# A fused attention and FFN stack on eight cores: the column norm by a ones product, Ln and Exp

**Profiler page.** The page is one execution under the profiler, slowest core; times in us unless marked ns, Lnnn a source line. Parts: engine busy times, 40 slices in busy tenths (PEclk is TensorE's granted clock), DMA queues, the critical chain, the costliest instruction groups (busy, mean ns, idle before and its releaser), DMA issues. The chain is left out here.

```text
span 1364.2 us, 19506 instructions; the slowest of 8 cores (1344.7 to 1364.2 us)
## 1 busy us (share of the span) xinstructions
PE 1284.8 (94%) x6442; PEld 965.0 (71%) x6442; DVE 1132.9 (83%) x1547; ACT 956.1 (70%) x1674; POOL 1000.3 (73%) x768
## 2 busy tenths in 40 slices
PE   4899999999999999999999999999989489988899
PEld 2577777777777777777777777777668266665787
DVE  4999999999999999999999999999863477867521
ACT  4588788778788778878788778877764356766400
POOL 2589999999999999999999999999884133225300
PEclk9999999999999999999999999999999699987788
DMA  4766655555565445555556455555911510136301
GB/s 129 149 135 152 161 124 132 128 124 127 110 135 128 108 109 112 126 130 124 113 125 134 113 109 108 126 128 111 221 44 43 163 66 17 39 108 209 108 24 39
DMA packets 166760, 156.57 MB, mean 115 GB/s; under 512 B 11906, under 2 KB 145860, under 8 KB 165380
## 3 DMA queue, kind: packets, MB, share of 16 engines
q1 hardware_dynamic: 166660, 155.33, 48.1%
HBM read 78.74 MB, written 9.44 MB: 65 GB/s over the span
## 5 line engine op out<-in xcount | busy, mean ns | idle before, releaser
L676 POOL TENSOR_TENSOR a_q_T_lo<-a_q_T_raw,a_q_T_hi 128x512 fp32r<-128x512 f32 x256 | 329.4, 1287 | 52.9 <-ACT a_q_T_raw L989 52.9
L759 PE MATMUL a_qT_and_c<-a_k_expT,a_ctxT 128*128 128x512 f32 x512 | 265.5, 600 | 3.5 <-issue 2.9
L668 POOL TENSOR_TENSOR a_q_sm<-a_q_sm,a_q_inv 128x1024 f32<-128x1024 f32 x128 | 243.9, 1905 | 8.0 <-DVE a_q_inv L1153 8.0
L988 ACT CAST a_q_T_hi<-a_qT_and_c 128x512 fp32r<-128x512 f32 x256 | 150.0, 586 | 94.6 <-PE a_qT_and_c L767 91.8
L767 PEld LDWEIGHTS a_qT_and_c<-a_ident,a_q_sm 128*128 128x128 f32 x1024 | 125.8, 144 | 67.0 <-issue 57.8
L974 ACT ACTIVATE a_k_exp<-a_k_bank,a_k_neg 128x1024 f32<-128x1024 f32 x126 | 141.5, 1123 | 42.9 <-DVE a_k_neg L1129 42.9
L1129 DVE TENSOR_REDUCE a_k_neg<-a_k_bank 128x1 f32<-128x1024 f32 x126 | 150.2, 1192 | 19.1 <-PE a_k_bank L95 19.1
L1149 DVE TENSOR_REDUCE a_q_sum<-a_q_sm 128x16 f32<-128x1024 f32 x128 | 153.8, 1201 | 13.1 <-ACT a_q_sm L979 13.1
L1143 DVE TENSOR_TENSOR a_q_sm<-a_q_wide,a_q_neg 128x1024 f32<-128x1024 f32 x128 | 156.7, 1224 | 4.4
L1140 DVE TENSOR_REDUCE a_q_neg<-a_q_wide 128x16 f32<-128x1024 f32 x128 | 150.6, 1176 | 10.4 <-PE a_q_wide L95 10.4
L767 PE MATMUL a_qT_and_c<-a_ident,a_q_sm 128*128 128x128 f32 x1024 | 155.6, 275 | 2.0 <-ACT a_q_T_raw L989 2.0
(11 more groups left out here) (287 smaller groups left out, 2935.5 us busy)
## 6 DMA issues: line engine op xcount, KB each, us to landing
a_k_expT<-a_k_blocks SPq DMA_DIRECT2D x512, 128.0 KB, 3.2
a_ctx_raw<-in_ctx_dram SPq DMA_DIRECT2D x32, 512.0 KB, 7.3
a_x<-in_x_dram SPq DMA_DIRECT2D x32, 512.0 KB, 6.4
a_ctxT<-in_ctx_T_dram SPq DMA_DIRECT2D x32, 512.0 KB, 4.7
b_wq_raw<-in_L_xattn_Wq_dram SPq DMA_DIRECT2D x8, 512.0 KB, 10.0
wo_raw<-in_L_xattn_Wo_dram SPq DMA_DIRECT2D x4, 1024.0 KB, 11.8
sign_raw<-in_L_ffn_sign_dram SPq DMA_DIRECT2D x4, 1024.0 KB, 13.4
x_scratch<-a_o SPq DMA_DIRECT2D x4, 512.0 KB, 2.8
```

The costliest lines, as they stand in the source:

```text
L668: nc.gpsimd.tensor_tensor(sm, sm, q_inv[n % 2][:, :].unsqueeze(2).to_broadcast([P, 2 * H0, D0]), ALU.mult).then_inc(q_normed, 1)
L676: nc.gpsimd.tensor_tensor(lo, raw, hi.bitcast(F32), ALU.subtract).then_inc(q_low, 1)
L759: nc.tensor.matmul(c_bank[:, :], ctxT[i % 2][:, m], k_expT[i % 2][:, m], start=(m == 0), stop=(m == KT - 1)).then_inc(c_step, 1)
```

**Timings so far.**

- time, median of 3 runs: 1358.47 us
- lowest and highest run: 1357.17, 1362.16 us
- the profiled execution (its slowest core, 4; the profile gives its span as its time): 1364.2 us
- spans of the eight cores in it: 1344.7 to 1364.2 us
- busy: TensorE, VectorE, ScalarE, GpSimd: 94%, 83%, 70%, 73% of the span

**Task.**

```python
qh = jnp.einsum('bcn,oc->bon', q, Wq).reshape(b, HEADS, DIM_HEAD, -1)   # 8 heads of 64
kh = jnp.einsum('bcn,oc->bon', k, Wk).reshape(b, HEADS, DIM_HEAD, -1)
vh = jnp.einsum('bcn,oc->bon', v, Wv).reshape(b, HEADS, DIM_HEAD, -1)
qh = jax.nn.softmax(qh, axis=-2) * SCALE                                # SCALE = 1/8
kh = jax.nn.softmax(kh, axis=-1)
context = jnp.einsum('bhdn,bhen->bhde', kh, vh)
out = jnp.einsum('bhde,bhdn->bhen', context, qh).reshape(b, HIDDEN, -1)
out = jnp.einsum('bcn,oc->bon', out, Wo) + bo[None, :, None]            # 128 x 1024 per batch
norm = jnp.maximum(jnp.sqrt(jnp.sum(out * out, axis=1, keepdims=True)), 1e-12)
return out / norm * g * np.sqrt(DIM)                                    # DIM = 128
...
x = x + _L0_xattn_ref(_layernorm(x, axis=-1), ctx_4096, ctx_4096, ...)
x = x + _L0_ffn_ref(_layernorm(x, axis=-1), ...)
x = x + _L1_xattn_ref(_layernorm(x, axis=-1), ctx_4096, ctx_4096, ...)
x = x + _L1_ffn_ref(_layernorm(x, axis=-1), ...)
```

**Patch.** The norm's sums go onto all partitions at once: a 128x128 matrix of ones is the weight and half a row of squares (512 columns) moves through, twice per batch. ScalarE takes Ln of the sums in PSUM and then Exp of -0.5 times that. The column sums, the floor on VectorE, the power on GpSimd and the eight transposes go. The gain (times the root of 128, times 256 as a shift against the floor) is put into ScalarE's pass that adds the bias; VectorE bounds the inverse root and multiplies. The factor 1/8 moves from the inverse key sums of each batch into the combined weights, once. A batch has 64 ticks in place of 32, and all pieces are placed anew. A padding tile keeps the addresses behind it where they were.

```diff
--- before.py
+++ after.py
@@ -44,6 +44,7 @@
 WO_LOW_AT = {4: (0,), 5: (1,), 6: (2,), 7: (3,), 8: (4, 5), 9: (6, 7)}
 WO_USED_AT = {6: (0,), 7: (1,), 8: (2, 3), 9: (4, 5, 6, 7)}
 FFN_KEPT = 44 * 1024 // 4
+NORM_SHIFT = 256.0
 GELU_C = 0.7978845608028654
 GELU_A = 0.044715
 
@@ -104,35 +105,36 @@
 
 
 
-TICKS = 4
+TICKS = 8
 TILE, PAIR, BATCH = TICKS, 2 * TICKS, KT * TICKS
 EVERY = {"norm_q": PAIR, "low_q": TILE, "turn_q": TILE, "add_to_c": TILE, "make_q": PAIR, "copy_q": TILE, "exp_q": PAIR, "invert_sum": PAIR, "less_max": PAIR}
 
 
 AT = {
...
-    "row_scale": -22, "norm_q": 6, "add_x": 76, "inverse_norm": 55, "low_q": 14, "low_xn": -17, "low_ctx": -68,
...
-    "make_out1": 50, "make_out0": 43, "turn_q": 13, "mix_heads": 34, "make_k3": -35, "add_to_c": 3, "make_k1": -50,
-    "spread_norms1": 67, "spread_norms0": 63, "make_k0": -57, "make_k2": -44, "make_q": -7, "sum_squares": 56,
...
+    "mix_heads": 59, "make_k3": -80, "add_to_c": -5, "make_k1": -117, "make_k0": -128, "make_k2": -96, "make_q": -25,
+    "sum_squares0": 105, "sum_squares1": 118, "make_vo": -511, "turn_first": 233, "up_first": 304,
...
+    "make_routes": 103, "make_slot_values": 116, "make_route": 421, "take_out0": 80, "log_norm0": 101,
+    "log_norm1": 116, "invert_norm0": 104, "invert_norm1": 140, "exp_k1": -111, "high_ctx": -175, "scale_mix": 54,
...
 }
 QUAD = 32
@@ -398,7 +400,7 @@
         ones = sb("ones", [P, P])
         bo, g = sb("bo", [P, 1]), sb("g", [P, 1])
         vo = sb("vo", [P, H0, P])
-        g_scaled = sb("g_scaled", [P, 1])
+        gain = sb("gain", [P, 2])
         consts = sb("consts", [P, 3])
         minus_half = sb("minus_half", [P, KT])
         carrier = sb("carrier", [P, 1])
@@ -416,11 +418,11 @@
         q_T = [landing(f"q_T{half}", [P, KT // 2, T0, P]) for half in range(2)]
         c_sb = sb("c_sb", [P, HD0])
         mix_hl = landing("mix_hl", [P, T0, P])
-        sq, n_max, n_inv = sb("sq", [P, DM]), sb("n_max", [P, KT]), sb("n_inv", [P, KT])
+        sq = sb("sq", [P, DM])
         x1_stats = sb("x1_stats", [P, 2, 6])
 
 
-        wide_weights_end = sb("wide_weights_end", [P, 8])
+        wide_weights_end = sb("wide_weights_end", [P, 23])
         f.z, f.zt, f.left = f.beneath(("z", [P, UH], F32), ("zt", [P, UH], F32), ("left", [P, SLOTS], F32))
         wqT = landing("wqT", [P, HD0])
         (wr_and_wrT, f.row0, f.row1, f.tiny, f.gate, f.esum, f.peak, f.top, f.mixT, f.picked, f.pickedT,
@@ -483,7 +485,7 @@
         xn_made, xn_low = sem("xn_made"), sem("xn_low")
         k_inverted, c_copied, mix_ready, mix_scaled, mix_split = (
             sem(n) for n in ("k_inverted", "c_copied", "mix_ready", "mix_scaled", "mix_split"))
-        mix_high, x1_seen, k_summed = sem("mix_high"), sem("x1_seen"), sem("k_summed")
+        mix_high, x1_seen = sem("mix_high"), sem("x1_seen")
 
         k_ready, k_maxed, k_exped, k_turned = sem("k_ready"), sem("k_maxed"), sem("k_exped"), sem("k_turned")
         k_shuffled = ring("k_shuffled", 2)
@@ -493,8 +495,8 @@
                              "q_stored", "q_low"))
         c_step = sem("c_step")
 
-        out_made, o_taken, n_ready, n_floored, n_powed, n_spread, o_scaled, x1_made = (
-            sem(n) for n in ("out_made", "o_taken", "n_ready", "n_floored", "n_powed", "n_spread", "o_scaled", "x1_made"))
+        out_made, o_taken, sq_summed, n_logged, n_inverted, o_scaled, x1_made = (
+            sem(n) for n in ("out_made", "o_taken", "sq_summed", "n_logged", "n_inverted", "o_scaled", "x1_made"))
         block = ctx.enter_context(nc.Block())
 
         LAST = B - 1
@@ -637,7 +639,9 @@
 
             def scale_gain():
                 pool.wait_ge(vo_loaded, 16 * 4)
-                nc.gpsimd.tensor_scalar(g_scaled[:, :], g[:, :], float(P) ** 0.5, None, ALU.mult).then_inc(s_gain, 1)
+                nc.gpsimd.tensor_scalar(gain[:, 0:1], g[:, :], float(P) ** 0.5 * NORM_SHIFT, None, ALU.mult).then_inc(s_gain, 1)
+                pool.wait_ge(s_gain, 1)
+                nc.gpsimd.tensor_tensor(gain[:, 1:2], gain[:, 0:1], bo[:, :], ALU.mult).then_inc(s_gain, 1)
 
             def low_ctx(i):
                 done(pool, ctx_high, i)
@@ -680,11 +684,6 @@
                 hi, lo, raw = (part[:, :, :] for part in mix_hl)
                 nc.gpsimd.tensor_tensor(lo, raw, hi.bitcast(F32), ALU.subtract).then_inc(mix_split, 1)
 
-            def inverse_norm(i):
-                done(pool, n_floored, i)
-                done(pool, n_spread, 2 * i - 1)
-                nc.gpsimd.tensor_tensor(n_inv[:, :], n_max[:, :], minus_half[:, :], ALU.pow).then_inc(n_powed, 1)
-
             add_h = ffn_on_pool(nc, pool, f)
 
             def add_first():
@@ -702,7 +701,7 @@
 
             def step(u):
                 issue(u, ("row_scale", row_scale), ("norm_q", norm_q), ("add_x", add_x),
-                      ("inverse_norm", inverse_norm), ("low_q", low_q), ("low_xn", low_xn), ("low_ctx", low_ctx),
+                      ("low_q", low_q), ("low_xn", low_xn), ("low_ctx", low_ctx),
                       ("low_mix", low_mix))
                 issue_once(u, 0, ("scale_gain", scale_gain))
                 issue_once(u, LAST, ("add_first", add_first), ("own_scale", own_scale))
@@ -828,7 +827,7 @@
 
                     pe.wait_ge(s_vo, 2)
                 done(pe, c_copied, i)
-                done(pe, o_scaled, 2 * (i - 1))
+                done(pe, n_logged, 2 * (i - 1) + 1)
                 for h in range(H0):
                     lo = D0 * (h % 2)
                     mm = nc.tensor.matmul(o_bank[0][lo:lo + D0, (h // 2) * P:(h // 2 + 1) * P],
@@ -839,35 +838,24 @@
                 done(pe, q_low, KT * i + (half + 1) * (KT // 2) - 1)
                 if half == 0:
                     done(pe, mix_split, i)
-                    done(pe, o_scaled, 2 * (i - 1) + 1)
+                    done(pe, n_logged, 2 * (i - 1))
                 out = o_bank[1 - half][:, :].rearrange("p (a n) -> p a n", n=P)
                 for t in range(T0):
                     mm = product(nc, out, [m[:, t] for m in mix_hl[0:2]], [m[:, :, t] for m in q_T[half][0:2]],
                                  t == 0, t == T0 - 1)
                 mm.then_inc(out_made, 1)
 
-            def sum_squares(i):
-
-                done(pe, o_taken, 2 * i + 1)
-                for t in range(KT):
-                    mm = nc.tensor.matmul(o_bank[1][:, t:t + 1], sq[:, t * P:(t + 1) * P], ones[:, 0:1], start=True, stop=True)
-                mm.then_inc(n_ready, 1)
-
-            def spread_norms(i, half):
-
-                done(pe, n_powed, i)
-                for t in range(KT // 2):
-                    at = half * (KT // 2) + t
-                    mm = nc.tensor.transpose(o_bank[half][:, t * P:(t + 1) * P], n_inv[:, at:at + 1].to_broadcast([P, P]),
-                                             ident[:, :])
-                mm.then_inc(n_spread, 1)
+            def sum_squares(i, half):
+
+                done(pe, o_taken, 2 * i + half)
+                nc.tensor.matmul(o_bank[1 - half][:, :], ones[:, :], sq[:, half * HALF:(half + 1) * HALF], start=True,
+                                 stop=True).then_inc(sq_summed, 1)
 
             def step(u):
                 issue(u, ("make_out1", make_out, 1), ("make_out0", make_out, 0), ("turn_q", turn_q),
                       ("mix_heads", mix_heads), ("make_k3", make_k, 3), ("add_to_c", add_to_c),
-                      ("make_k1", make_k, 1), ("spread_norms1", spread_norms, 1),
-                      ("spread_norms0", spread_norms, 0), ("make_k0", make_k, 0), ("make_k2", make_k, 2),
-                      ("make_q", make_q_pair), ("sum_squares", sum_squares))
+                      ("make_k1", make_k, 1), ("sum_squares0", sum_squares, 0), ("sum_squares1", sum_squares, 1),
+                      ("make_k0", make_k, 0), ("make_k2", make_k, 2), ("make_q", make_q_pair))
                 issue_once(u, 0, ("make_vo", make_vo))
                 issue_once(u, LAST, ("turn_first", turn_first), ("up_first", up_first),
                            ("turn_first_query", turn_first_query), ("score_first", score_first),
@@ -1008,27 +996,38 @@
 
             def take_out(i, half):
                 done(act, out_made, 2 * i + half)
+                done(act, o_scaled, 2 * (i - 1) + half)
                 if i == 0 and half == 0:
-                    act.wait_ge(vo_loaded, 16 * 4)
+                    act.wait_ge(s_gain, 2)
                 if half == 0:
-                    done(act, n_ready, i - 1)
-
                     done(act, x1_seen, 2 * (i - 2) + 1)
                     if 0 <= i - 2 < OWN:
                         landed(act, x1_stored, i - 2)
                 nc.scalar.activation(sq[:, half * HALF:(half + 1) * HALF], o_bank[1 - half][:, :], ACT.Square, bias=bo[:, :])
                 nc.scalar.activation(o_sb[i % 2][:, half * HALF:(half + 1) * HALF], o_bank[1 - half][:, :], ACT.Identity,
-                                     bias=bo[:, :]).then_inc(o_taken, 1)
```

(70 more changed lines are left out.)

**Estimate beforehand.** TensorE was taken to set the pace in the first attention, at 30.77 us per batch. 1358.5 - 27.5 (lighter TensorE) + 2 (waits, a table load or two) = 1333 us, range 1323 to 1350.

**Effect.** Slower: a run takes 9.0% more time than it did.

The changed kernel took 1486.62 us (median of 5 runs, the kernel before 1358.47 us). Two of the five runs fell in a slower state of the chip (1545.86 and 1556.84 us), and the ratio comes from the other three (1480.36 to 1486.62 us): 1.0902, 95% interval 1.0859 to 1.0945.

The account below looks back on a forecast made before the run.

Parts of the forecast that it names:

- a lighter TensorE: Per-batch work of TensorE in the first attention: 0.86 us less per batch, 27.5 us in 32 batches.
- waits of the new order: New order of the pieces puts some waits back on TensorE; 2 us given to that and a table load or two.
- The strongest way to slower: In the loop, Ln served from another table than Exp: four switches per batch, ScalarE 32.4 us, about 1410 us; 7%.
- ScalarE's sum: ScalarE's work per batch: from 24.6 us to 27.3 with four added passes, or 32.4 with four table switches.
- The other way that I named: A bad order, TensorE waiting for the logarithm before the next heads' product, could eat the gain; no chance of its own.
- VectorE gets further from the bound: In the first attention, VectorE, at 95% busy, loses a floor and a small multiply; no time was given.
- TensorE's own sum: Per batch, column sums (1.70 us) and transposes (0.88) go, two fp32 products (1.72) come: 0.86 us less.

**Why the prediction was wrong.**

**Main cause: the table loads.** I forecast 1333 us, 27.5 us less by a lighter TensorE and 2 us for waits of the new order; measured were 1487 us against 1358. The step that failed is that one table serves Ln and Exp through the loop without a load between them. I took this from the kernel before, where one load stands for the whole stretch, but that stretch has no Ln. The change brought 128 loads of 1283 ns into the loop. Put alone into the kernel before, as a Ln over 128x1 that no engine waits for, they cost 7.5% (1462 us, 1.0750). In the new order, with the load of x right behind the shuffle, they cost 91 us: 1478 us with them, 1387 without. Taken out of the changed kernel by themselves they gave only 0.8% (ratio 1.0819), since the load of x held the queue of SyncE at nearly the same pace, as told below. In the trace they show as a 2.67 us wait of TensorE per batch for the Ln; in the runs without them it is gone. TensorE's granted clock in the loop, 1.00 before, was 0.94, and 0.72 over the 6 us behind such a wait. That part is not the loads' alone: with one table but the load of x ahead of the shuffle, TensorE waited up to 4.5 us ahead of the context product and the clock was 0.93; with the loads alone in the kernel before, and waits of at most 1.0 us, it stayed at 1.00.

The Trainium skill (ScalarE: Activation LUTs, What ACT_TABLE_LOAD costs) gives about 1283 ns for a load, and every load here agrees; it adds about 1380 ns for a drain at each switch, which these rows do not show: a load starts 0.02 us behind the end of the pass ahead of it, and the Ln 0.02 us behind the load. The same page (Table sets: the hidden batching unit) has Ln and Exp together in the set natural_log_exp_and_others, and names one load for Ln followed by Exp. The measurement differs for a placement that is left to the tools: 128 loads in the loop. It agrees once that set is named by hand: 5 loads in the whole kernel.

**The strongest way to slower was named rightly, with 7%, and sized too small.** I said four switches per batch, ScalarE at 32.4 us per batch and 1410 us. The count was right (128 loads in 32 batches), the sum was the wrong bound: the batch took 34.57 us with ScalarE at 91% in the loop. In the kernel before, with the loads alone, it took 34.03 us with ScalarE at 87%. An engine that works in order does not need to be full to set the pace; a load delays all that stands behind it. The loads belonged on the path that TensorE waits for, and not in ScalarE's sum alone: all 5.1 us of them on top of TensorE's 29.9 would give 35.0 us, an estimate much nearer to the 34.57. The other way that I named, TensorE waiting for the logarithm ahead of the next heads' product, is the wait of 2.67 us; it came only together with the loads.

**"VectorE gets further from the bound" failed.** It lost the floor and the small multiply, about 1.0 us per batch (167 and 864 ns), but its last multiply went from one PSUM and one SBUF input to two in SBUF, and waits for GpSimd's running instruction: 2041 ns in place of 728 in the run with one table and x in its place, 2.6 us per batch. Replacing it there by a pass with one SBUF input of the same size took 30 us off (1387 to 1357). A batch in the middle of the loop fell by it from 30.83 to 29.91 us. In the kernel before, the SBUF input alone cost 0.93% (1372 us). The Trainium skill (SBUF — State Buffer, Who interferes with whom) says that a VectorE instruction with two SBUF inputs contends with a GpSimd instruction that reads SBUF, and calls the port pair that the two engines share an exclusive lock. The trace agrees: a multiply that started at 608.96, within a GpSimd instruction of 608.55 to 610.47, ended at 611.02, and in the changed kernel all 60 multiplies that started within an instruction of GpSimd ended 545 to 553 ns behind it.

**The new order: forecast at 2 us, in truth a limit of its own behind the others.** SyncE issues the load of x, which waits for GpSimd's last add, ahead of the shuffle of the keys; in the changed kernel the shuffle went out 12 us after its data stood. With the loads present this cost about nothing (a ratio of 1.0902 against 1.0894 with x right behind the shuffle). With the loads gone it cost 85 us: 1472 against 1387. So either repair alone gave less than 1%, and both together 7%, about 95 us. The same order of the two loads in the kernel before cost nothing (1357 us), because there the add is early.

**What was right: TensorE's own sum.** 1.70 + 0.88 us out and 1.72 in, 0.86 us per batch. With one table, x in its place and the multiply replaced, a batch in the middle of the loop takes 29.91 us, 0.88 under the 30.79 of before, with TensorE busy all the time. Even then the kernel took 1357 us and not 1333, so the 2 us for waits of the new order were too few as well: the four batches between 137 and 282 us took 26 us more than four later ones, and TensorE is about 22 us less busy in the first 300 us. VectorE waits for x there, which stands in SyncE's queue behind the store of the first batches' output and the shuffle. That last part is read from the trace and was not tried by itself, and the place that I gave to the load of x may have a share in it.

**What to carry to other kernels.**

A new ScalarE function in a loop is first a question of tables: count the loads that the program really has, and where two functions share a set, name the set. An engine's spare time per batch does not pay for such a load if it issues in order and others wait for what stands behind it. Where several engines stand within a few per cent of the pace, taking away one cause shows nothing until the next is gone too; test the causes in pairs, and each one alone in the kernel before.

**What was not expected of the hardware.**

- Four table loads of 1283 ns per batch, and a Ln over 128x1 behind every second of them, with ScalarE at 80% busy before, lengthened the batch by 3.3 us in an order made without them.
- A multiply with two SBUF inputs over 128x512 took from 627 to 2584 ns in these runs, by what GpSimd was doing as it started: in the changed kernel it always ended 0.55 us behind the GpSimd instruction within which it had started; with one input in PSUM it took 703 to 749.
- After a wait of 2.67 us TensorE's granted clock was 0.72 over the next 6 us, and a 128x512 pass took 0.63 us where it takes 0.40; with the loads in the kernel before, and waits of at most 1.0 us, the clock in the loop stayed at 1.00.
